# Scan rows stacked as high and low parts, a shared C product, and routing by chunk in a decoder kernel

## What was changed

In the scan, the low part of a row lies 64 partitions below its high part (32 below, for the last 32 channels), and the selector has a one for both, so that one product replaces two. VectorE multiplies by B straight out of PSUM (`drive`), in place of ScalarE's copy and GpSimd's product. GpSimd takes 1120 of the 1792 columns of the C product. In the experts, the weights of the first ones are loaded and split earlier, the shared experts come first in each chunk with rows of ones from DRAM, and the routing is worked out chunk by chunk: the first ahead of the experts, each later one in 20 parts between the experts of the chunk before it. Loops over chunks are written out.

```diff
+POOL_COLS = 1120
+ROUTE_PARTS = 20
 # scan, TensorE
-                for w, (hi, lo) in enumerate(((m_dlhi, m_dllo), (m_duhi, m_dulo))):
-                    mm(ps[:, bank + w, 0:CHUNK], m_rep[:, g, :], hi[:, cols], start=True, stop=False)
-                    ins = mm(ps[:, bank + w, 0:CHUNK], m_rep[:, g, :], lo[:, cols], start=False, stop=True)
+                    pe.wait_ge(m_dbe.sem, m_dbe.at(NCH * i + c - 1))
+                if g < 64 // DG:
+                    sel, rows = m_rep[:, g, :], (m_dla[:, cols], m_dua[:, cols])
+                else:
+                    if i < MQ:
+                        pe.wait_ge(m_lob.sem, m_lob.at(2 * (c // 2) + 2))
+                    sel, rows = m_repb[64:128, g - 64 // DG, :], (m_dlb[64:128, cols], m_dub[64:128, cols])
+                for w in range(2):
+                    ins = mm(ps[:, bank + w, 0:CHUNK], sel, rows[w], start=True, stop=True)
...
 # scan, VectorE
+            dve.wait_ge(m_hi.sem, m_hi.at(2 * h + 1))
+            v.tensor_tensor(half(m_dla[64:128], h), dl[0:64], half(m_dla[0:64], h).bitcast(F32), ALU.subtract).then_inc(m_lo.sem, 1)
+            dve.wait_ge(m_hi.sem, m_hi.at(2 * h + 2))
+            v.tensor_tensor(half(m_dua[64:128], h), half(m_du[0:64], h), half(m_dua[0:64], h).bitcast(F32), ALU.subtract).then_inc(m_lo.sem, 1)
...
+        def drive(i, c):
+            cols = slice(CHUNK * c, CHUNK * c + CHUNK)
+            dve.wait_ge(m_rpm.sem, m_rpm.at(NCH * i + c + 1))
+            v.tensor_tensor(m_dbu[:, i % 2, cols], ps[:, 5 + 2 * (c % 2), 0:CHUNK], m_bb[:, cols], ALU.mult).then_inc(m_dbe.sem, 1)
...
+            h = m_h[:, i % 4, POOL_COLS:T]
+            dve.wait_ge(m_scan.sem, m_scan.at(i + 1))
+            v.tensor_tensor(h, h, m_cc[:, POOL_COLS:T], ALU.mult).then_inc(m_hc.sem, 1)
...
+        for c in range(NCH):
+            drive(0, c)
+        for i in range(MG):
+            scan(i)
+            if i == 0:
+                remainders(0)
+                remainders(1)
+            if i + 1 < MG:
+                drive(i + 1, 0)
+                drive(i + 1, 1)
+            if i + 1 < MG:
+                drive(i + 1, 2)
+                drive(i + 1, 3)
+            weigh(i)
 # scan, ScalarE
-                                     ACT.Exp, scale=m_a[:, g:g + 1])
-                copy(m_dr[:, i % 2, CHUNK * c:CHUNK * c + CHUNK], ps[:, bank + 1, 0:CHUNK]).then_inc(m_rpe.sem, 1)
+                                     ACT.Exp, scale=m_a[:, g:g + 1]).then_inc(m_rpe.sem, 1)
 # scan, GpSimd
-            p.tensor_tensor(m_dbu[:, i % 2, :], m_dr[:, i % 2, :], m_bb[:], ALU.mult).then_inc(m_dbu_rdy.sem, 1)
+            h = m_h[:, i % 4, 0:POOL_COLS]
+            pool.wait_ge(m_scan.sem, m_scan.at(i + 1))
+            p.tensor_tensor(h, h, m_cc[:, 0:POOL_COLS], ALU.mult).then_inc(m_hcp.sem, 1)
 # experts, loads
+        load_gate_up(0, NE, 0)
+        load_gate_up(1, NE + 1, 1)
+        load_down(0, NE, 0)
+        for c in range(NCH):
+            load_chunk(c, c == NCH - 1)
...
+                load_routing(c, a["c_ones"][e, cols], e, e)
...
 # experts, VectorE
+        for part in range(ROUTE_PARTS):
+            choose(0, part)
...
+            if not last:
+                for part in range(ROUTE_PARTS):
+                    expert(NEX * c + 2 + part, part % 2)
+                    choose(c + 1, part)
 # experts, ScalarE
+            if layer == 1 and stages == 6:
+                gate_up_leading(0, 0)
+                gate_up_leading(1, 1)
+                down_leading(0, 0)
             norm(4 + layer)
...
+            act.wait_ge(r_mm.sem, r_mm.at(c + 1))
+            nc.scalar.activation(r_m[:, TPC * c:TPC * c + TPC, :].rearrange("p a b -> p (a b)"), ps[0:TILE, 4 + c, 0:TPC * NE],
+                                 ACT.Exp, scale=-1.0).then_inc(r_ex.sem, 1)
...
+        choice_out(0)
 # experts, TensorE
         gate_up(0, 0, 0)
         gate_up(0, 1, 1)
+        turn_choice(0)
```

More of the change, by code:

```diff
@@ L156, in build @@
     m_h = sb("m_h", [128, 4, T])
-    m_rep = sb("m_rep", [DI, MG, 128], F32R)
+    m_rep = sb("m_rep", [128, 64 // DG, 128], F32R)
+    m_repb = sb("m_repb", [128, 32 // DG, 128], F32R)
     m_bsel = sb("m_bsel", [DTR + 2 * NS, 2, 128])
@@ L161, in build @@
     m_end = cursor[0]
-    cursor[0] = pad_base
-    m_dr = sb("m_dr", [128, 2, T])
     cursor[0] = t1_base
-    m_dlhi = sb("m_dlhi", [DI, T], F32R)
-    m_dulo = sb("m_dulo", [DI, T], F32R)
+    m_dla = sb("m_dla", [128, T], F32R)
+    m_dub = sb("m_dub", [128, T], F32R)
     cursor[0] = ud2_base
-    m_duhi = sb("m_duhi", [DI, T], F32R)
-    m_dllo = sb("m_dllo", [DI, T], F32R)
+    m_dua = sb("m_dua", [128, T], F32R)
+    m_dlb = sb("m_dlb", [128, T], F32R)
     cursor[0] = feat_base
@@ L285, in build @@
     r_rden = sb("r_rden", [TILE, NT])
-    r_wt = sb("r_wt", [NEX, T])
+    r_wt = sb("r_wt", [NE, T])
     cursor[0] = phase_base
     e_xhi = sb("e_xhi", [128, KD, T], F32R)
+    cursor[0] = after_q
     e_wgu = sb("e_wgu", [128, 2, 2 * D])
@@ L516, in load_down, with load_routing @@
             sp.dma_start(e_wd[:, j, :], a["W_exp"][e][:, 2 * D:3 * D]).then_inc(e_dld[j].sem, 16)
-        def load_routing(c, e, j):
+        def load_routing(c, row, e, j):
             sp.wait_ge(e_upr.sem, e_upr.at(NEX * c + e - 1))
-            sp.dma_start(e_tw[:, j, :], rw_dram[e, bass.ds(CHUNK * c, CHUNK)].partition_broadcast(128)
-                         ).then_inc(e_tld[j].sem, 16)
-        def load_chunk(c, last):
[L525 to L530, removed]
+            sp.dma_start(e_tw[:, j, :], row.partition_broadcast(128)).then_inc(e_tld[j].sem, 16)
@@ new lines, in keep_choice @@
+        def keep_choice(c):
+            cols = slice(CHUNK * c, CHUNK * c + CHUNK)
+            sp.wait_ge(r_te.sem, r_te.at(c + 1))
+            sp.dma_start(rw_dram[:, cols], r_wt[:, cols]).then_inc(r_st.sem, 16)
+        def load_chunk(c, last):
+            cols = slice(CHUNK * c, CHUNK * c + CHUNK)
+            for e in range(2):
+                load_routing(c, a["c_ones"][e, cols], e, e)
+                load_gate_up(NEX * c + e + 2, e, e)
+                load_down(NEX * c + e + 1, 0 if e else NE + 1, 1 - e)
+            if c == 0:
+                keep_choice(0)
+            sp.wait_ge(r_st.sem, r_st.at(16 * (c + 1)))
+            for lo, hi in ((1, NEX // 2 - 2), (NEX // 2 - 2, NEX // 2 - 1)):
+                with sp.Fori(lo, hi) as i:
+                    for j in range(2):
+                        e = 2 * i + j
+                        load_routing(c, rw_dram[e - 2, cols], e, j)
+                        load_gate_up(NEX * c + e + 2, e, j)
+                        load_down(NEX * c + e + 1, e - 1, 1 - j)
+                if lo == 1 and not last:
+                    keep_choice(c + 1)
@@ L541, in _ @@
[L541 to L548, removed]
+                    load_down(NEX * c + e + 1, NE if j else NE - 1, 1 - j)
+        load_gate_up(0, NE, 0)
[3 more added lines that the diff above has]
+            load_chunk(c, c == NCH - 1)
@@ L641, in _, with scan @@
             v.tensor_tensor(half(m_du, h), dl, half(m_u, h), ALU.mult).then_inc(m_dl.sem, 1)
[L642 to L646, removed]
-        dve.wait_ge(m_bce.sem, m_bce.at(2 * NCH))
-        for i in range(MG):
+            dve.wait_ge(m_hi.sem, m_hi.at(2 * h + 1))
+            v.tensor_tensor(half(m_dla[64:128], h), dl[0:64], half(m_dla[0:64], h).bitcast(F32), ALU.subtract).then_inc(m_lo.sem, 1)
+            dve.wait_ge(m_hi.sem, m_hi.at(2 * h + 2))
+            v.tensor_tensor(half(m_dua[64:128], h), half(m_du[0:64], h), half(m_dua[0:64], h).bitcast(F32), ALU.subtract).then_inc(m_lo.sem, 1)
+        dve.wait_ge(m_bce.sem, m_bce.at(2 * NCH))
+        def drive(i, c):
+            cols = slice(CHUNK * c, CHUNK * c + CHUNK)
+            dve.wait_ge(m_rpm.sem, m_rpm.at(NCH * i + c + 1))
+            v.tensor_tensor(m_dbu[:, i % 2, cols], ps[:, 5 + 2 * (c % 2), 0:CHUNK], m_bb[:, cols], ALU.mult).then_inc(m_dbe.sem, 1)
+        def scan(i):
             dve.wait_ge(m_rpe.sem, m_rpe.at(NCH * (i + 1)))
-            dve.wait_ge(m_dbu_rdy.sem, m_dbu_rdy.at(i + 1))
+            dve.wait_ge(m_dbe.sem, m_dbe.at(NCH * (i + 1)))
             if i >= 4:
@@ L655, in _, with weigh, remainders @@
                                  0.0, ALU.mult, ALU.add).then_inc(m_scan.sem, 1)
+        def weigh(i):
+            h = m_h[:, i % 4, POOL_COLS:T]
             dve.wait_ge(m_scan.sem, m_scan.at(i + 1))
-            v.tensor_tensor(m_h[:, i % 4, :], m_h[:, i % 4, :], m_cc[:], ALU.mult).then_inc(m_hc.sem, 1)
+            v.tensor_tensor(h, h, m_cc[:, POOL_COLS:T], ALU.mult).then_inc(m_hc.sem, 1)
+        def remainders(h):
+            dl = m_delta[64:DI, NSEQ // 2 * h:NSEQ // 2 * h + NSEQ // 2, :].rearrange("p a b -> p (a b)")
+            dve.wait_ge(m_hib.sem, m_hib.at(2 * h + 1))
+            v.tensor_tensor(half(m_dlb[96:128], h), dl, half(m_dlb[64:96], h).bitcast(F32), ALU.subtract).then_inc(m_lob.sem, 1)
+            dve.wait_ge(m_hib.sem, m_hib.at(2 * h + 2))
```

(172 more changed lines are left out.)

71 lines of the change are left out of this document (22 added, 49 removed).

## What the kernel has to compute

```python
# layer 0, selective scan: 96 channels d, 16 states n, per token
delta = softplus(delta_r @ dt_proj_W.T + dt_proj_b) * 0.001
delta_A = exp(delta * A);  delta_B_u = delta * Bp * u
state = delta_A * state + delta_B_u
y = sum_n(state * Cp) + u * D
# layer 1, experts: 32 routed in 8 groups of 4, and one shared MLP
scores = sigmoid(x @ router_w)
grouped = (scores + router_bias).reshape(T, 8, 4)
masked = where(group is among the 4 best by the sum of its two best, 0, grouped)
idx = top_k(masked, 8);  w = 2.5 * scores[idx] / sum(scores[idx])
out = sum_k w_k * (silu(x @ gate_k) * (x @ up_k)) @ down_k
out = out + (silu(x @ sw_gate) * (x @ sw_up)) @ sw_down
```

## The kernel as it stood

| what | value |
|---|---|
| profiled execution's own time; its span | 2737.15 us; 2735.4 us |
| busy, share of the span: PE, DVE, ACT, POOL | 90%, 60%, 44%, 53% |
| granted clock of TensorE, mean | 0.923 |
| 115 to 160 us: busy PE, DVE, ACT, POOL, of 45 us | 29.06, 44.86, 16.65, 33.21 |
| 2160 to 2200 us: busy PE, DVE, ACT, POOL, of 40 us | 14.18, 24.00, 6.48, 6.22 |
| 2200 to 2700 us: busy PE, DVE, ACT, POOL, of 500 us | 490.59, 314.79, 319.10, 315.97 |

### Profiler output for the unedited kernel

The page is one execution under the profiler, slowest core; times in us unless marked ns, Lnnn a source line. Parts: engine busy times, 40 slices in busy tenths (PEclk is TensorE's granted clock), DMA queues, the critical chain, the costliest instruction groups (busy, mean ns, idle before and its releaser), DMA issues. The chain is left out here.

```text
span 2735.4 us, 48855 instructions
## 1 busy us (share of the span) xinstructions
PE 2458.7 (90%) x15001; PEld 1649.2 (60%) x15001; DVE 1633.8 (60%) x2577; ACT 1197.6 (44%) x2353; POOL 1439.9 (53%) x1231
## 2 busy tenths in 40 slices
PE   5667999699999999999999989888788589999997
PEld 2444666355555555555555745677666478888896
DVE  4896777556556565566555232566455556666655
ACT  3442222345555455554554021333333266666654
POOL 0461555466666666676665100355356156665664
PEclk8566999799999999999999999899689599999998
DMA  1000110000000000000000200000000055555564
GB/s 46 0 0 14 31 30 20 29 16 18 19 21 23 18 18 21 24 18 18 21 23 11 74 0 0 3 0 0 1 0 0 13 163 166 153 160 157 158 167 133
DMA packets 97663, 122.36 MB, mean 45 GB/s; under 512 B 18481, under 2 KB 75405, under 8 KB 97614
## 3 DMA queue, kind: packets, MB, share of 16 engines
q1 hardware_dynamic: 97614, 121.71, 15.8%
HBM read 112.12 MB, written 2.08 MB: 42 GB/s over the span
## 5 line engine op out<-in xcount | busy, mean ns | idle before, releaser
L1094 ACT ACTIVATE b_pt<-ps 125x448 f32<-125x448 f32 x768 | 393.9, 547 | 406.9 <-PE ps L1687 386.6
L1370 POOL TENSOR_TENSOR b_sum<-b_pt 125x448 f32<-125x448 f32 x384 | 432.2, 1146 | 216.0 <-PE ps L1712 196.5
L731 DVE TENSOR_REDUCE b_mx<-ps 128x1 f32<-128x500 f32 x672 | 402.1, 670 | 160.7 <-PE ps L1671 160.7
L1703 PE MATMUL ps<-b_pt,b_kvr 125*64 125x448 f32 x1536 | 331.0, 551 | 12.5 <-ACT q_ctx L956 12.5
L1685 PE MATMUL ps<-q_all,b_khi 128*125 (+1 forms) x768 | 300.8, 392 | 3.5 <-DMA b_q<-b_mrow 2.4
L1469 POOL TENSOR_TENSOR e_gulo<-e_wgu,e_guhi 128x512 fp32r<-128x512 f32 x136 | 192.0, 1412 | 171.8 <-ACT e_guhi L956 170.1
L1687 PE MATMUL ps<-b_q,b_klo 128*125 128x448 f32 x768 | 281.3, 366 | 0.0
L1671 PE MATMUL ps<-b_khi,b_q 96*128 96x500 f32 x672 | 255.0, 430 | 5.5 <-DVE b_khi L726 5.5
L1961 PE MATMUL ps<-e_xhi,e_guhi 128*128 (+1 forms) x544 | 201.4, 370 | 10.4 <-issue 10.4
L723 DVE TENSOR_TENSOR b_klo<-ps,b_khi 64x375 fp32r<-64x375 f32 x128 | 69.9, 546 | 235.0 <-ACT b_khi L956 233.0
L1961 PE MATMUL ps<-e_xhi,e_gulo 128*128 (+1 forms) x544 | 200.9, 369 | 0.0
(11 more groups left out here) (265 smaller groups left out, 4903.8 us busy)
## 6 DMA issues: line engine op xcount, KB each, us to landing
e_wgu<-in_W_exp SPq DMA_DIRECT2D x136, 256.0 KB, 2.8
e_tw<-route_rows SPq DMA_DIRECT2D x136, 224.0 KB, 3.4
e_wd<-in_W_exp SPq DMA_DIRECT2D x136, 128.0 KB, 2.5
b_kv<-in_ctx SPq DMA_DIRECT2D x32, 375.0 KB
b_rrep<-b_rec SPq DMA_DIRECT2D x256, 28.0 KB, 1.8
a_wq<-in_Wq SPq DMA_DIRECT2D x16, 128.0 KB, 2.1
a_wo<-in_Wo_T SPq DMA_DIRECT2D x16, 128.0 KB, 2.1
x_tok<-in_x SPq DMA_DIRECT2D x1, 1792.0 KB, 9.3
```

The costliest lines, as they stand in the source:

```text
L731: v.tensor_reduce(b_mx3[:, j, k // 3, k % 3:k % 3 + 1], ps[:, k % 3, 0:4 * KP], AX.X, ALU.max).then_inc(b_mxd.sem, 1)
L1094: nc.scalar.activation(b_pt[:, c % 4, CHUNK * g:CHUNK * g + CHUNK], ps[0:KP, 3 + (2 * c + g) % 3, 0:CHUNK], ACT.Exp).then_inc(b_exp.sem, 1)
L1370: ins = p.tensor_tensor(b_sum[:, half], b_pt[:, 2 * u % 4, half], b_pt[:, 2 * u % 4 + 1, half], ALU.add)
L1703: ins = mm(ps[64 * g:64 * g + 64, 6, 0:CHUNK], b_kvr[:, c, :], b_pt[:, c % 4, CHUNK * g:CHUNK * g + CHUNK], start=c == 0, stop=c == KC - 1 ...
```

## On the chip

Faster: a run takes 1.0% less time than it did.

The changed kernel took 2704.22 us (median of 4 runs, 2696.84 to 2706.38) beside 2732.69 us of the kernel before (4 runs): a ratio of 0.9895, 95% interval 0.9867 to 0.9923, so 28 us faster. Later executions of the kernel before, beside which the experiments are set, had medians of 2728.86 us (19 runs) and 2725.07 us (8 runs); against those the gain is 25 and 21 us. A ratio is that of all runs, not of the two medians, and can differ from theirs by 0.001.

The account below looks back on a forecast made before the run. It took VectorE to bound the scan loop and all of the routing to lie on the path at the expert layer. Terms: 5 + 33 - 4 = 34 us gained; predicted 2700 us, range 2684 to 2717.

Parts of the forecast that it names:

- Start of the experts: Start of the expert layer: first down product near 2163 instead of 2198, a gain of 33 us.
- Scan loop: Scan loop, bound by VectorE: a group takes 7.9 us against 9.5; about 5 us gained after losses.
- 18 us off VectorE: Scan loop: drives from PSUM and a smaller C product save VectorE 18 us over twelve groups.
- the remainders: Scan: four remainders of 1.1 us in the first group and two more before it cost about 7 us.
- three scans held by up to 3.7 us each: Scan loop: adding states starts only after the second drive and holds the next scan three times, up to 3.7 us.
- New waits among the experts: Among the experts: later routing quarters on VectorE, between experts, cost 4 us of new waits on PE.

Follow-up runs that it names:

- the scan part alone: The kernel before with only the scan hunks of the change, experts as before: 2725.54 us beside 2728.86 us, ratio 0.9987.
- five variants: Kernel before with only the scan or only the expert change; changed kernel with the store moved, later routing parts left out, or all routing first: 2688.73 to 2725.54 us.

## Review

### Why the time came out as forecast, and which steps did not

**The main cause** of the 28 us is that three quarters of the routing left the path to the first expert. From the first router product to the first activation weighed by a routing weight the kernel took 56.9 us before and 19.7 us after; with all four chunks' routing put back ahead of the experts, and nothing else changed, that stretch took 47.8 us and the whole kernel 2723.97 us, a ratio of 0.9972 to the kernel before, where the change has 0.9895. So this alone makes some 20 of the 28 us.

**Start of the experts: right, also in size.** The forecast was 33 us, since only a quarter of the routing stays ahead of the first expert, with the first down product 25 us behind the first router product. It came 24.3 us behind it, where it had been 58.9, a gain of 34.6; to the first weighed activation the gain is 37.2 us.

**Scan loop: right in its terms, not in their sum.** The forecast took 18 us off VectorE, set against them about 7 for new subtractions (the remainders) and three scans held by up to 3.7 us each, and called 5 us what is left; at their full size these terms leave nothing. So it came: a group takes 7.72 us for a forecast 7.9, the first group is 6.6 us longer than that, three scans are held for 11.8 us in all, and from the first scan to the last the kernel takes 103.1 us where it took 104.5. The 6.9 us by which the first scan output comes earlier in the profile are gained ahead of the loop, where the forecast counted only more work: the first scan starts at 99.2 us in place of 105.7, because VectorE reads the first products from PSUM and no longer waits for a copy on ScalarE and a product on GpSimd. That 5 lies near 6.9 is luck. With the scan part alone the profile gains 5.0 us and the runs have a ratio of 0.9987 (0.9973 to 1.0001).

**New waits among the experts: the step that failed.** I allowed 4 us and looked for them in the routing parts on VectorE. From the first to the last weighed activation the kernel lost 19.6 us. Three steps make 16.6 of it: in each of the first three chunks the time from expert 29 to expert 30 is 8.65 to 9.35 us in place of 3.46. The load queue has the store of the next chunk's routing there, which waits for the routing to be copied, and the loads of experts 30 and 31 wait behind it. With that store issued behind the chunk's loads, and nothing else changed, the steps are 3.62 to 3.79 us, the stretch is 18.1 us shorter and the kernel takes 2688.73 us, a ratio of 0.9852 (0.9829 to 0.9874). What VectorE's parts cost is smaller, though still more than the 4 us allowed: leaving out 19 of 20 parts of each later chunk shortens sixty experts by 9.9 us, while the steps remain. In the changed kernel the store stands in plain sight between two stretches of loads; I did not ask what it waits for.

**The untouched stages: not forecast.** The attentions and the gated MLP between the scan and the router were 6.3 us shorter in the profile after, which hides about a third of the loss just told. The largest difference lies in one stretch of the second layer with the same work, 236.2 us at a mean granted clock of 0.86 before (1761.0 to 1997.2 us) and 230.1 us at 0.91 after. In seven profiles, of the two kernels and five variants, they take 1907.3 to 1915.9 us; both kernels with the expert layer as before have 1915.9 us, the five with the new one less. But those two profiles were taken in executions near the long end of what their kernels show: 2737.15 us, where 31 executions of the kernel before range from 2722.35 to 2738.12 us, and 2732.99 us, the longest of ten with the scan part alone. So the 6.3 us lie within the scatter of one kernel, and that the change has a hand in them is not shown.

So a forecast of 34 us came near a measured 28 partly by luck. One term was too kind by 15.6 us, and others made up most of it: in the profiled pair, which is 30.8 us apart, the start of the experts gave 4.2 us more than forecast, the scan 1.9, at another place than forecast, and the untouched stages 6.3.

### What to carry to other kernels

Where work is done for all items before the first is used, ask whether it can be cut so that only the first items' share stands ahead of the pipeline: look for the first consumer, and for consumers that do not need it at all. When a transfer that waits for results joins a queue of prefetches, place it behind the prefetches that are due; a queue that issues nothing for 7 us shows on the timeline ahead of the engines' waits. A stage's gain is counted by what its next holder allows: a group of 7.7 us in place of 9.5 shortened the way from the first of twelve scans to the last by 1.4 us only, since three scans were held by the sums and the first group took on new work. And look at how a loop starts: here the first scan began 6.5 us earlier, as its inputs came by a shorter way.

### What the runs showed of the hardware

VectorE and GpSimd do not slow each other down by degrees here; one stands until the other is through. The timeline of the kernel before, VectorE and GpSimd:

```profile
134.19 3.88 DVE L654 TENSOR_TENSOR_SCAN m_h<-m_da,m_dbu 128x1792 f32<-128x1792 f32 x1
138.10 5.65 DVE L657 TENSOR_TENSOR m_h<-m_h,m_cc 128x1792 f32<-128x1792 f32 x1
...
134.25 7.61 POOL L1317 TENSOR_TENSOR m_dbu<-m_dr,m_bb 128x1792 f32<-128x1792 f32 x1 [1.87 <-ACT m_dr L956]
```

GpSimd starts 0.06 us behind the scan and lasts 7.61 us, which is the scan's 3.88 and 3.73 more; the C product, begun as the scan ends, finishes 1.89 us after GpSimd does (143.75 and 141.86), and alone it takes 2.02 us. The Trainium skill states this as a rule ("SBUF — State Buffer", section "Who interferes with whom"): a VectorE instruction with two SBUF inputs and a GpSimd instruction that reads SBUF exclude each other, the later one stands until the earlier is done, and VectorE with at most one SBUF input, outside its two-port modes, is free of it. The traces agree: the drives, with one input from PSUM, take 0.60 to 0.63 us in all of the 48 cases, most of them beside GpSimd's 2.58 us product.

The same shows where I had not looked. In the first chunk's routing after the change, four of VectorE's operations take 1.88 to 2.13 us, among them a 64-column comparison (2.13 us at 2137.09, its neighbours 0.22 us), each beside a GpSimd subtraction of 2.08 to 2.13 us that started just before it. One of the four, of 1.88 us, has a single SBUF input (0.22 us where GpSimd is idle), so having one input does not always keep VectorE free; whether it ran in a two-port mode no trace tells. With all four chunks' routing in a row the first chain, beside these subtractions, took 16.1 us (2124.62 to 2140.75), and the third and fourth, without them, 9.0 us (2150.74 to 2159.78) and 8.8 us to its last operation's start (2159.78 to 2168.61).
